# Reordering the expert-stage input work and the output projection in a four-layer recurrent kernel

### What does this kernel compute?

```python
def layer(x):                       # four times, with other blocks
    xn = layernorm(x)
    s  = attention(xn)              # layers 0, 1, 3: 16 heads of 64, causal; then @ Wo
    g  = silu(ffn(xn))              # layers 0, 3: experts
    return x + s * g

# experts, layer 3 (layer 0: gelu, another rule for capacity)
xg  = x[disp_tok].reshape(E, cap, Dm)
h   = silu(einsum('ecd,edh->ech', xg, W1) + b1[:, None, :])
out = einsum('ech,ehd->ecd', h, W2) + b2[:, None, :]
y   = zeros((N, Dm)).at[disp_tok].add((out * gate).reshape(E * cap, Dm))
```

### Which lines change?

Three edits. In `out`, TensorE waits for both `z` chunks and then for the bank, and runs the eight products column block by column block, both pairs in a row, instead of one pair's four blocks and then the other's. In the expert stages, the three loads of `eld` are issued behind the first weight load instead of ahead of it (in layer 0 also behind the row fetch of unit 2), and VectorE does the index arithmetic of `cols`, with its waits, ahead of the low half of x instead of behind it. The hints that load ScalarE's function table ahead of `esplit` are gone; the load is then placed where the first function that needs it stands.

```diff
--- before.py
+++ after.py
@@ -369,10 +369,9 @@
 
 def expert_order(od, L):
     n, per = UNITS[L], UNITS[L] // 8
-    od.add("eld", L)
     if L == 0:
         od.add("xrows", L, 2)
-    od.extend([("ew", L, 0), ("ew", L, 1), ("esplit", L, 0), ("cols", L, 0), ("ew", L, 2)])
+    od.extend([("ew", L, 0), ("eld", L), ("ew", L, 1), ("esplit", L, 0), ("cols", L, 0), ("ew", L, 2)])
     if L == 0:
         od.extend([("wld", 1, i) for i in range(len(PIECES[1]))] + [("ald", 1)])
     for u in range(n):
@@ -967,12 +966,13 @@
                 a = m.A[L]
                 both = ((pl.earlier(*k, 2), p - 1), (k, p))
                 w.wait_ge(s.a_in, {0: 16 * 6, 1: 16 * 7, 3: 16 * 9}[L])
-                w.wait_ge(s.free[b], uses)
-                for chunk, pair in both:
+                for chunk, _ in both:
                     w.wait_ge(*pl.weighed(*chunk))
-                    for n in range(4):
+                w.wait_ge(s.free[b], uses)
+                for n in range(4):
+                    for chunk, pair in both:
                         t = mm(ps[:, n * 128:n * 128 + 128], a.z[pl.chunk(*chunk) % 4][:, n * 128:n * 128 + 128], a.wo[:, pair, :],
-                               pair < p and n == 0, pair == p and n == 3)
+                               pair < p, pair == p)
                 t.then_inc(s.full[b], 1)
             elif kind == "nbias":
                 a = m.A[3]
@@ -1384,8 +1384,6 @@
             elif kind == "esplit":
                 L, ex = k
                 e = m.E[L]
-                if ex == 0:
-                    S.preload_act_table_set("silu_and_others" if L else "gelu_and_others")
                 if ex < 2:
                     w.wait_ge(s.early[ex], 16 * (1 if L == 0 else 3))
                     raw = m.stage[ex]
@@ -2208,8 +2206,6 @@
                 L, u = k
                 e, W = m.E[L], share(L, u)
                 xg = e.xg[u % 5]
-                w.wait_ge(s.e_x, od.nth(*item))
-                V.tensor_tensor(e.xt[u % 3][1][:, 0:W].bitcast(FR), ps[:, 0:W], e.xt[u % 3][0][:, 0:W], ALU.subtract).then_inc(s.free[b], 1)
                 nf, ni = e.nf[u % 4], e.ni[u % 4]
                 w.wait_ge(s.e_in, 48 * (1 if L == 0 else 2))
                 w.wait_ge(s.x_rows[u % 5], rows_count(L, u))
@@ -2227,6 +2223,8 @@
                 for wd, c in parts:
                     ins = V.tensor_copy(ni[0:wd, c], nf[0:wd, c])
                 ins.then_inc(s.e_to, 1)
+                w.wait_ge(s.e_x, od.nth(*item))
+                V.tensor_tensor(e.xt[u % 3][1][:, 0:W].bitcast(FR), ps[:, 0:W], e.xt[u % 3][0][:, 0:W], ALU.subtract).then_inc(s.free[b], 1)
             elif kind == "down":
                 L, u = k
                 e, W = m.E[L], share(L, u)
```

More of the change, by code:

```diff
@@ L969, in run @@
                 w.wait_ge(s.a_in, {0: 16 * 6, 1: 16 * 7, 3: 16 * 9}[L])
+                for chunk, _ in both:
+                    w.wait_ge(*pl.weighed(*chunk))
                 w.wait_ge(s.free[b], uses)
-                for chunk, pair in both:
-                    w.wait_ge(*pl.weighed(*chunk))
-                    for n in range(4):
+                for n in range(4):
+                    for chunk, pair in both:
                         t = mm(ps[:, n * 128:n * 128 + 128], a.z[pl.chunk(*chunk) % 4][:, n * 128:n * 128 + 128], a.wo[:, pair, :],
-                               pair < p and n == 0, pair == p and n == 3)
+                               pair < p, pair == p)
                 t.then_inc(s.full[b], 1)
```

### What did one profiled run look like?

The page is one execution under the profiler, slowest core; times in us unless marked ns, Lnnn a source line. Parts: engine busy times, 40 slices in busy tenths (PEclk is TensorE's granted clock), DMA queues, the critical chain, the costliest instruction groups (busy, mean ns, idle before and its releaser), DMA issues.

```text
span 2116.2 us, 31637 instructions
## 1 busy us (share of the span) xinstructions
PE 1923.7 (91%) x9838; PEld 1218.6 (58%) x9838; DVE 1380.5 (65%) x3812; ACT 963.0 (46%) x1993; POOL 1228.1 (58%) x1600
## 2 busy tenths in 40 slices
PE   5999999999894899999999898988789999988985
PEld 3555555555594565565565466867556555544554
DVE  7787788887344766666666445445568888766733
ACT  2434444444454445555555434445234445454443
POOL 1568977777543447677677700011256676798743
PEclk7999999999997899999999989999789999999998
DMA  5244222232243334433444120000312223222233
GB/s 141 64 113 133 64 69 54 48 71 51 74 140 83 85 69 93 109 88 84 105 101 92 41 83 21 1 12 1 90 36 70 53 56 86 58 75 67 55 109 100
DMA packets 125968, 155.57 MB, mean 74 GB/s; under 512 B 21880, under 2 KB 66200, under 8 KB 125544
## 3 DMA queue, kind: packets, MB, share of 16 engines
q1 hardware_dynamic: 121704, 145.42, 27.5%
q0 software_dynamic: 4096, 8.12, 1.2%
HBM read 47.84 MB, written 17.40 MB: 31 GB/s over the span
## 4 chain that ended last, share of the span: by engine, by line
PE 60%; DVE 12%; POOL 12%; issue 9%; ACT 4%; DMA 1%; SPq 1%; POOLq 0%; DVEq 0%; ACTq 0%
PE P L824 59%; POOL acc L1575 4%; POOL yd L1592 3%; POOL xg L1583 2%; DVE P L1970 2%; POOL pr L1553 1%; ACT pr L1339 1%; POOL acc L1572 1%; DVE mx L1959 1%; DVE mx L1980 1%; DVE qB L1932 1%; DVE bst L1871 1%; PE P L911 0%; DMA xg<-xs,sidx 0%; ACT hq L1283 0%
## 5 line engine op out<-in xcount | busy, mean ns | idle before, releaser
L1575 POOL TENSOR_TENSOR acc<-acc,pr 128x512 f32<-128x512 f32 (+3 forms) x768 | 675.7, 903 | 57.4 <-ACT pr L1339 32.8
L1339 ACT ACTIVATE pr<-P 128x512 f32<-128x512 f32 (+1 forms) x768 | 397.1, 568 | 346.6 <-PE P L824 316.1
L824 PE MATMUL P<-pr,vt 128*64 128x512 f32 (+3 forms) x2304 | 444.7, 505 | 19.0 <-POOL pr L1553 18.1
L824 PE MATMUL P<-qA,kA 128*128 128x512 f32 (+2 forms) x1024 | 411.9, 406 | 16.6 <-ACT pr L1339 14.2
L1553 POOL TENSOR_SCALAR_AFFINE_SELECT pr<-pr 128x256 f32<-128x256 f32 x384 | 156.5, 408 | 381.8 <-ACT pr L1339 304.7
L824 PE MATMUL P<-qB,kB 128*128 128x512 f32 (+2 forms) x1024 | 370.4, 367 | 0.0
L1959 DVE TENSOR_REDUCE mx<-P 128x1 f32<-128x512 f32 x384 | 245.7, 685 | 100.4 <-PE P L824 97.2
L824 PEld LDWEIGHTS P<-qA,kA 128*128 128x128 f32 x1024 | 194.9, 190 | 175.9 <-issue 75.9
L824 PEld LDWEIGHTS P<-pr,vt 128*64 128x64 f32 x2304 | 143.9, 138 | 237.6 <-issue 173.7
L1572 POOL TENSOR_TENSOR acc<-pr,pr 128x384 f32<-128x384 f32 x192 | 217.8, 1145 | 61.0 <-ACT pr L1339 60.6
L1970 DVE CUSTOM_DVE_ANT_0 P<-P,maskQ,mx 128x384 f32<-128x384 f32 (+3 forms) x384 | 191.3, 556 | 54.5 <-PE P L824 54.0
(11 more groups left out here) (335 smaller groups left out, 3110.1 us busy)
## 6 DMA issues: line engine op xcount, KB each, us to landing
qA<-hq SPq DMA_DIRECT2D x384, 128.0 KB
kA<-stage SPq DMA_DIRECT2D x168, 128.0 KB
qB<-qB SPq DMA_DIRECT2D x96, 128.0 KB, 2.4
kB<-stage SPq DMA_DIRECT2D x84, 128.0 KB
nr<-null_share SPq DMA_DIRECT2D x64, 128.0 KB, 2.9
yd<-in_c_zero SPq DMA_DIRECT2D x32, 128.0 KB, 2.7
w<-in_L_W SPq DMA_DIRECT2D x16, 256.0 KB, 5.3
xg<-xg SPq DMA_DIRECT2D x24, 129.0 KB
```

Of the source, the lines that this page charges most:

```text
L824: return P.matmul(out, lhs, rhs, start=start, stop=stop)
L1339: S.activation(a.pr[slot][:, r, 512 - wide:512], m.bank[b][:, 512 - wide:512], AF.Exp, scale=0.125).then_inc(s.free[b], 1)
L1575: G.tensor_tensor(acc[:, sl], acc[:, sl], pt[:, sl], ALU.add).then_inc(s.acc, 1)
```

### How fast was the old version?

| what | value |
|---|---|
| time, median of 3 | 2117.9 us (2115.39 to 2118.29) |
| time of the profiled execution | 2117.9 us |
| its span | 2116.2 us |
| busy: TensorE, VectorE, GpSimd, ScalarE | 1923.7, 1380.5, 1228.1, 963.0 us |
| chain that ended last: TensorE, VectorE, GpSimd, issue, ScalarE | 60%, 12%, 12%, 9%, 4% |
| mean granted TensorE clock | 0.947 of full speed |
| table loads of ScalarE at L1388 | 2, together 2.6 us |
| subtractions `ps - xth` to `xtl`, L2212 | 24, median 478 ns |

### What did the forecast say?

Barriers separate attention and expert stages, so delay at a stage's edge reaches the end unless slack absorbs it. Last projections 3.5, layer 0's experts 4.2 and layer 3's 2.9 sum to 10.6 us more: 2128.5 us, range 2122 to 2134.

### Faster or slower?

The edit cost 0.59% of the run time.

The changed kernel takes 2132.8 us (median of 9 executions, 2125.72 to 2139.91) where the kernel before takes 2118.29 us (median of 9, 2114.45 to 2125.06). The ratio is 1.0059, 95% interval 1.0039 to 1.0080: slower by 8 to 17 us. The profiled execution of the changed kernel has a span of 2130.9 us at a mean granted clock of 0.943, against 2116.2 us at 0.947.

What follows compares the result with a forecast made beforehand.

Steps and rivals of the forecast that it cites:

- three terms: Last output projections 3.5 us, layer 0's expert stage 4.2 us, layer 3's expert stage 2.9 us; sum 10.6 us.
- The last projection of each attention stage: Output projection at attention's end: half the products move behind z, 0.8 to 2.0 us per layer, 3.5 us in all.
- Layer 0's expert stage: Start of layer 0's experts: low half of x behind index arithmetic, loads later; first product late, about 4.2 us lost.
- The terms that the prediction gave, 2.9 and 1 us: Layer 0's late start: first product about 576.5 instead of 573.58 with loads unmoved; loads landing perhaps 1 us later.
- TensorE then works on almost without a gap: Layer 0's expert stage, after the late first product: TensorE has almost no idle time, so about 4.2 us is lost.
- the order inside a unit has slack: Expert stages, within a unit: the changed order has slack; no cost was put in the sum.
- Layer 3's expert stage: Start of layer 3's experts: same late start as layer 0, part hidden, about 2.9 us lost.
- its discount: Layer 3's experts: second unit's products began only at 2053.38, behind other VectorE work, so part hidden: 2.9 us.
- The table loads: Two ScalarE function-table loads, 1.28 us each, move into waits or ahead of first activation: no gain, at most 1 us cost.

### Why was the prediction right, and where its terms were wrong?

The prediction said 2128.5 us, 10.6 us more than before, in a range of 2122 to 2134 us; the changed kernel takes 2132.8 us, and by the ratio 8 to 17 us more (12.5 us at its middle). Two causes make the loss. The output projection now waits for both z ahead of any product: that edit alone cost 5.3 us (ratio 1.0025, interval 1.0010 to 1.0039). The three edits of the expert stages without it cost 4.2 us (ratio 1.0020, interval 1.0006 to 1.0033); they are lost in layer 3's expert stage, where VectorE's low half of x now stands behind arithmetic that waits for tables. With that order alone the last scatter of the stage came 3.0 us later, while the time of the whole kernel (ratio 1.0009, interval 0.9996 to 1.0021) was too noisy to show it. The sum of the prediction was close partly by luck: of its three terms one was 2.9 us too small, one 0.9 us too small, and one, of 4.2 us, was not there at all.

- **The last projection of each attention stage, forecast 3.5 us in three layers: the mechanism was right, the size was not.** From the start of the last z to the start of the sum into sacc the six edges of the kernels with the new projection (the run with the filled gap left out) took 4.3 to 4.6 us, mean 4.50; the fifteen edges of the kernels without it took 1.94 to 2.86 us, mean 2.38. That is 2.12 us for each layer, 6.4 us for three, and more than the 2.0 us that the prediction gave as the most for one. The prediction priced only the half that moves behind z. That half costs about 1.7 us where both kernels run at half clock there (3.78 us for 16 records, 2.08 us for 8). The rest is that all 16 ran slow, 3.5 to 3.8 us at a granted clock of 0.50 to 0.56, where the eight of the old order ran at the full clock in seven cases of fifteen (1.16 us). The new order of the eight products costs nothing that is seen by itself: away from the edges, 16 records take mostly 1.95 to 2.05 us in both kernels.
- **Why the clock is low there is only partly known.** TensorE stands idle for 3.5 to 4.3 us ahead of those products, where before it was 2.5 to 3.2 us. Filling the gap with discarded products, so that it was as short as before, gave 0.54, 0.71 and 0.50 of the full clock and edges of 4.43, 3.55 and 4.56 us; that the longer gap is the cause is therefore not shown. The Trainium skill ("TensorE: Matmul & The Clock Gate", "What's actually happening") says that the default state is throttled and that activity releases the throttle; the up products of layer 0 in the changed kernel agree: behind 7.15 us without work they ran at a granted clock of 0.50 from 577.68 to 581.65, and from 582.48 on, with TensorE at work all the time between, at 1.00. The last projections do not settle it: behind 2.5 to 3.2 us of idle time, eight records ran at the full rate in seven cases and slower in eight.
- **Layer 0's expert stage, forecast 4.2 us: wrong, it costs nothing that the traces show.** The late start came, and a little larger: the first product 7.9 us behind the first transpose instead of 3.2, that is 4.7 us. Of this, 2.75 us is VectorE's order (alone: 5.95 us), and the rest is the tables landing later behind a row fetch and a weight load: 6.6 to 7.2 us behind the first transpose in four runs, 4.6 to 6.0 us in the four with the loads first, 1.8 us in the mean where the prediction had 1 us. (The terms that the prediction gave, 2.9 and 1 us, make 3.9 us and not 4.2.) But the last scatter came 83.94 us behind the first transpose, against 83.89. The failed step was that TensorE then works on almost without a gap: TensorE had waited 4.41 us, at 586.70, for the rows of its unit 3, whose fetch is issued behind layer 1's weight loads, and the late start went into that wait. It is 1.71 us long with VectorE's order alone and 0.15 us in the changed kernel. With nothing changed but those weight loads issued later, the stage took 79.74 us, and with the change on top of that 83.82 us: without the slack the change costs 4.1 us there. That it is near the forecast 4.2 us is in part chance, as 1.42 us of TensorE's idle time in that run comes at unit 4, ahead of products that wait for the low half again. The prediction put this at nothing ("the order inside a unit has slack"); in the changed kernel itself such a gap of 0.71 us stands at 613.91.
- **Layer 3's expert stage, forecast 2.9 us: right in kind, too small, and its discount had no ground.** With all three edits of the stage the last scatter came 53.7 to 54.9 us behind the first transpose (three runs, mean 54.4), without any of them 50.2 to 51.1 (three runs, mean 50.5): 3.8 us. VectorE's order alone gave 53.2 us: it is the low half behind the arithmetic that waits for the tables. The loads issued later, alone, gave 51.0 us and a ratio of 0.9992 (0.9976 to 1.0009), no loss that can be told from how landings vary; in the mean of four runs each the tables landed 0.4 us later, where the prediction had perhaps 1 us. The prediction took part of the late start as hidden, because the second unit's products waited for VectorE until 2053.38. But TensorE was busy with the first unit until just before, and that wait was only 0.32 us (timeline of the kernel before):

```profile
2053.38 0.41 PE L824 MATMUL P<-xth,w1h 128*128 128x308 f32 x1 [0.32 <-DVE w1l L2206]
```

  So nothing was hidden: in the changed kernel the first product came 3.55 us later, the second unit's products 3.6 us and the first bias sum 3.8 us. From there on the chain runs through GpSimd's scatters, which took 36.7 us from first to last before, 36.7 us with all edits but the projection, and 37.6 us in the changed kernel, so that no slack behind took the delay up.
- **The table loads, forecast no gain and at most 1 us of cost: nothing speaks against it, but no run removed the hints alone.** The load that was ahead of the weight cast now stands right ahead of the first Gelu (579.33, 1.28 us, Gelu at 580.63). The Trainium skill ("ScalarE: Activation LUTs", "Step-by-step: what each stage is for") states that where the needed set of functions is not active, the compiler has placed the load right before the activation; the trace agrees, with 0.02 us between the two. From first product to first bias sum of layer 3 it is 9.1 us in the changed kernel and 8.9 us before, and VectorE's order alone, with the hints kept, makes 3.0 of the 3.8 us lost in that stage.

Added up from the stages: 6.4 + 0 + 3.8 = 10.2 us, inside the interval of 8 to 17 us; whether the 2.3 us up to its middle are more than noise is not shown. The profiled execution of the changed kernel also had an attention stage of 514.8 us in layer 3, 5.7 us more than before. The run with the new projection alone had 509.1 us there, and the runs with the old one 508.4 to 511.4, so this is not put down to the change; whether the change makes it more frequent stays open.

### What carries over to other kernels?

A delay at the start of a stage costs what is left after the next wait on something that the delay doesn't move: look for the first long idle time behind it, here a 4.4 us wait for rows, before adding it to the sum. Such a wait can be worth more than what it hides: with only layer 1's weight loads issued later, the kernel before took 2116.55 us instead of 2121.64. Work that waits for a load should stand behind work that doesn't, on an engine that runs in order; and products that can run while the last operand is still being made should be issued ahead of the wait for it. Price the work at the edge of a stage at the clock seen there, not at the clock of the dense part.

### What was not expected of the hardware?

Short groups of products behind a stage's edge ran at full or at half clock in ways that the idle time ahead of them didn't settle: eight records behind 3.19 us of idle time took 1.16 us in the kernel before and 2.08 us in the kernel with the later loads alone, with the same order of instructions on TensorE. Timeline of the latter:

```profile
2044.82 2.08 PE L823 MATMUL P<-wo,z 128*128 128x128 f32 x8 [3.19 <-DVE z L2021]
```

In the kernel before the granted clock was 1.00 there, here it was 0.50. And of nine last projections with 16 records behind the last z, with 2.5 to 4.3 us of idle time ahead, none ran at the full clock throughout: they took 2.77 to 3.79 us, where 16 records at the full clock take 1.95 us.
